# One-head queries kept in memory and filled by DMA; routing spreads on 128 rows

## The chip, the cores and the metric

The kernel runs on one core of a Trainium2 chip. The metric is the time of one execution on the device in microseconds. Of the kernel before there are three runs: 1732.77, 1735.65 and 1738.59 us, median 1735.65.

## What is computed

Eight sequences of 512 tokens with 128 features go through one layer, cut here to what matters:

```
x = x + layernorm(attn_block(layernorm(x)))
x = x + layernorm(expert_block(layernorm(x)))

attn_block(x):                       # 16 heads of 8 features
  xn   = rmsnorm(x)
  keep = the 64 best keys of each query by an index score (4 index heads), causal
  ao   = softmax(q k^T / sqrt(8), only kept keys) v wo
  x    = x + ao
  xn2  = rmsnorm(x)
  out  = x + sum over 4 experts of weight_e * (gelu(xn2 w1_e + b1_e) w2_e + b2_e)   # the best 2 weights

expert_block(h):                     # 8 experts of width 336
  score_e = softmax(h router)_e, kept for the first k experts, k chosen per token by a small network
  out     = sum over experts of score_e * ((silu(h gate_e) * (h up_e)) down_e)
```

Matrix products are done in f32 with a high and a low part (three products: high by high, high by low, low by high).

## The kernel before, in words

The program is one instruction stream for each engine, written out by hand, with semaphores between them. It has two loops over the eight sequences (called batches here).

**First loop** (attention and the four experts). The heads form four groups g of four heads. A head takes 32 partitions: its key strip `k_g` and its query strip `q_g` hold three parts of 8 features each, and row 24 of the strip is 1 in the keys and 0 in the queries. To score one head alone, GpSimd makes `q_m` from `q_g` with all strips but one set to zero (`one_head_each`, L345 to L351: one operation for head 0, L346, and three for the others, L349). That is done twice for each group: once with plain queries (`first_queries`, L359) and once after the shift (`body`, L363).

The order for a group is: TensorE's `max_scores` (L1191: for each row block and pair of heads the mask times `nbig`, L1200, and the scores, L1201), whose maxima VectorE takes, negated, in `row_max` (L790, reduction L795); TensorE transposes these maxima (`shift_transpose`, L1209), ScalarE copies them as four rows `nmT` (L475); TensorE spreads the four rows to 128 partitions with `selnm` (`shift_spread`, L1219); VectorE adds the result to `q_g` (`shift`, L786), so that row 24 of each strip holds the negated maximum; GpSimd makes `q_m` again; and TensorE computes the shifted scores (`soft_scores`, L1243: mask L1227, scores L1228), ScalarE their exponentials (L485), TensorE the sums over values (L1238), and `out_transpose` (L1256) and VectorE's `normalise` (L800) finish the group. Maxima of group g+2 follow the end of group g. `q_m` has two buffers, by g modulo 2.

In the same stage VectorE ranks the index scores of the next batch (`rank_keys`, `rounds`, `pick`) and finishes the batch before (`tail_stats`, `tail_out`: four scalings at L829 and an add at L832). TensorE's 12 products per index block, ScalarE's relus and the next batch's keys and queries stand between the groups by hand.

The experts follow: TensorE's `hidden`, ScalarE's activation in two copies (L534), GpSimd's low part `h_lo` (L383), TensorE's `expert_sum` (L1309). The four routing weights stand in three bf16 parts, 12 rows `wT`, and `expert_spread` (L1319, matmul L1324) spreads one weight to 128 partitions with `esel1`, with 12 rows on either side. `wT` lies in a buffer that the query split uses, and ScalarE waits before its copy (L541).

**Second loop** (the eight experts). For each of 21 blocks n: gate and up products (six matmuls), one spread of the routing scores (`spread`, L1440, matmul L1445) with 24 rows of `esel2` and `wT2`, and three matmuls of `expert_sum` for block n-3. ScalarE does the activation (L614) and the high part (L622), VectorE two products (L1045, L1053), GpSimd the low part (L416). The next batch's normalisation, small network and routing lie between the blocks: on VectorE after blocks 0, 1, 7 and 11 to 15, on TensorE after 6, 8, 10 and 17.

SyncE only loads constants and inputs, and stores the result (L300 to L326).

Of the kernel before, what the change touches and what calls it, by code (L numbers as in the profile page):

```python
# [24 lines left out]
P = 128  # L25
# [25 lines left out]
C_HEAD = C_SPLIT + 9  # L51
C_GW = C_HEAD + R
# [20 lines left out]
def build(nc, x, proj, small1, w1, w2, small2, gate, up, down, cident, cmask, csel, clow, cexp, out):  # L73
    cmask, cexp = cmask.bitcast(BF16), cexp.bitcast(BF16)
    with ExitStack() as ctx:
# [5 lines left out]
        def sig(name, per=1):  # L81
# [42 lines left out]
        badT_ps, badT_ready, qm_ready = sig("badT_ps", NT), sig("badT_ready", NT), sig("qm_ready", 2 * G)  # L124
# [3 lines left out]
        nmT_ps, nmT_ready, shift_ps, qs_ready = sig("nmT_ps", G), sig("nmT_ready", G), sig("shift_ps", G), sig("qs_ready", G)  # L128
# [15 lines left out]
            sig("consts2_in"), sig("staged2_used"), sig("weights2_hi"), sig("weights2_lo"))  # L144
        weights2_in = [sig("weights2_in0"), sig("weights2_in1"), sig("weights2_in2")]
# [35 lines left out]
        selnm = sb("selnm", [R, P], F32R)  # L181
        esel1 = sb("esel1", [3 * E1, E1, P], BF16)
# [46 lines left out]
        wT = kq_u[0:3 * E1, 0, :].bitcast(BF16)[:, 0:T]  # L229
# [15 lines left out]
        esel2 = sb("esel2", [3 * E2, N2, P], BF16)  # L245
# [3 lines left out]
        wT2 = sb("wT2", [3 * E2, 2, T], BF16)  # L249
# [50 lines left out]
        def _(sp):  # L300
# [6 lines left out]
            sp.dma_start(esel1[:, :, :], cexp[0:3 * E1, 0:E1 * P].rearrange("p (e n) -> p e n", e=E1))\  # L307
              .then_inc(consts_in.sem, 16)
            sp.dma_start(scratch[0:R, 4096:4096 + P], csel).then_inc(consts_in.sem, 16)
# [5 lines left out]

            sp.wait_ge(split_done.sem, split_done.at(NB - 1, NSPLIT))
            for n, (src, cols, _, _) in enumerate(SPLIT2):
                sp.dma_start(stage2[:, n, 0:cols], src).then_inc(weights2_in[n].sem, 16)
            sp.wait_ge(xmid_done.sem, NB)
            sp.dma_start(esel2[:, :, :], cexp[0:3 * E2, E1 * P:].rearrange("p (e n) -> p e n", e=N2))\  # L320
# [9 lines left out]
        def _(pool):  # L330
# [5 lines left out]
            pool.wait_ge(filled.sem, 5)  # L336
            nc.gpsimd.memset(v_aug[:, :, :, DH:DH + 1], 1.0).then_inc(filled.sem, 1)
            pool.wait_ge(filled.sem, 6)
            pool.wait_ge(consts_in.sem, 16 * 10)
# [4 lines left out]

            def one_head_each(b, g):  # L345
                nc.gpsimd.tensor_tensor(q_m[:, g % 2, 0, :], q_g[:, g, :].bitcast(F32),  # L346
                                        sm1[:, C_HEAD:C_HEAD + 1].broadcast_to([P, T]), ALU.mult)
                for r in range(1, R):
                    last = nc.gpsimd.tensor_scalar(q_m[:, g % 2, r, :], q_g[:, g, :].bitcast(F32),  # L349
                                                   sm1[:, C_HEAD + r:C_HEAD + r + 1], 1.0, ALU.mult, ALU.mult)  # L350
                last.then_inc(qm_ready.sem, 1)  # L351
# [7 lines left out]
            def first_queries(b, g):  # L359
                pool.wait_ge(split_done.sem, split_done.at(b, HI + G + g + 1))  # L360
                one_head_each(b, g)

            def body(b, tail, ahead, front):  # L363
                for g in range(G):
                    pool.wait_ge(qs_ready.sem, qs_ready.at(b, g + 1))
                    one_head_each(b, g)
# [8 lines left out]
                if ahead:  # L375
                    first_queries(b + 1, 0)
# [8 lines left out]
                if ahead:  # L385
                    move_mask(b + 1)
                    first_queries(b + 1, 1)
# [8 lines left out]
            first_queries(0, 0)  # L396
            first_queries(0, 1)
# [21 lines left out]
            power(rs, ve, NT, var2_ready, 1, rstd2_ready)  # L419
            pool.wait_ge(weights2_hi.sem, len(SPLIT2) + 1)  # L420
# [11 lines left out]
        def _(act):  # L432
# [6 lines left out]
            act.wait_ge(consts_in.sem, 16 * 10)  # L439
            nc.scalar.copy(gw_hi[:, :], sm1[:, C_GW:C_GW + E1]).then_inc(weights_hi.sem, 1)  # L440
            weights_high(1)
            act.wait_ge(filled.sem, 6)
# [54 lines left out]
            def body(b, tail, ahead, front):  # L497
# [31 lines left out]
                for n in range(N1):  # L529
# [55 lines left out]
            act.wait_ge(consts2_in.sem, 16)  # L585

# [9 lines left out]
            def front_weights(b, par):  # L596
                act.wait_ge(wT2_ps.sem, wT2_ps.at(b, 1))
                nc.scalar.copy(wT2[:, par, :], V1b[0:3 * E2, 0:T]).then_inc(wT2_ready.sem, 1)
# [43 lines left out]
        def _(dve):  # L642
# [6 lines left out]
            nc.vector.tensor_copy(selnm[:, :], scratch[0:R, 4096:4096 + P]).then_inc(weights_lo.sem, 1)  # L649
# [184 lines left out]
            def body(b, tail, ahead, front):  # L834
                row_max(b, 0)
                row_max(b, 1)
                for g in range(G):
# [4 lines left out]
                    if g >= 1 and g + 1 < G:  # L842
                        shift(b, g + 1)
# [737 lines left out]
```

## Time and profile before

| | |
|---|---|
| profiled execution, its own time | 1735.55 us |
| span from first to last instruction | 1733.7 us |
| TensorE busy | 1463.8 us (84%) |
| VectorE busy | 1268.2 us (73%) |
| ScalarE busy | 861.7 us (50%) |
| GpSimd busy | 691.8 us (40%) |
| chain that ended last | TensorE 46%, VectorE 30%, issue 12%, GpSimd 6% |
| mean granted TensorE clock | 0.912 of full speed |

The shares are averages over the start (to about 107 us), seven batches of the first loop of 129 to 143 us each and an eighth of 125, a passage of some 30 us, and the second loop (about 1236 to 1732 us, 62 us a batch). A matmul's busy time reaches into that of the next one, so a busy TensorE isn't one at its peak: what a matmul costs is read from the distance of the starts.

### The profile page before, as it was taken

Reading aid. Unit: us, or ns where it says so; the run is one execution under the profiler, and the core shown is the slowest. Engines: PE = TensorE matmul, PEld = TensorE weight load, DVE = VectorE, ACT = ScalarE, POOL = GpSimd, SP = SyncE. Lnnn points to the kernel's source line nnn. Section 1 sums busy time; section 2 is a strip of 40 time slices with the busy share of each in tenths; the row PEclk is TensorE's granted clock in tenths of the full one; section 3 lists DMA queues with packets and bytes.
Section 4 is the critical chain, followed back from the end, with each engine's and each line's share of the span. In section 5 each row is a group of like instructions: output and inputs, shape, how many; then the busy total and the mean of one; then the engine's idle time right before and its main releaser. Section 6 shows DMA issues by size and latency. Waiting matters only on the chain.

```text
span 1733.7 us, 23208 instructions
## 1 busy us (share of the span) xinstructions
PE 1463.8 (84%) x7280; PEld 943.2 (54%) x7280; DVE 1268.2 (73%) x2670; ACT 861.7 (50%) x1486; POOL 691.8 (40%) x645
## 2 busy tenths in 40 slices
PE   3469888878897987888888888877699999999997
PEld 2344564554464465455455555435466666666665
DVE  5977878868877876886987886523766776776674
ACT  3324654753572464465457357336355444545543
POOL 3022353262263244335317227225444444554454
PEclk8579899989988988988999899998799999999999
DMA  3000000000000000000000002000000000000000
GB/s 132 1 1 1 1 1 1 1 1 0 0 0 1 0 0 1 0 0 1 0 0 0 1 1 96 1 1 4 1 1 7 7 1 6 6 1 6 6 7 7
DMA packets 4475, 13.03 MB, mean 8 GB/s; under 512 B 892, under 2 KB 1548, under 8 KB 3748
## 3 DMA queue, kind: packets, MB, share of 16 engines
q1 hardware_dynamic: 4388, 12.08, 1.9%
q8 instruction: 29, 0.48, 0.1%
q14 instruction: 58, 0.48, 0.1%
HBM read 9.99 MB, written 2.10 MB: 7 GB/s over the span
## 4 chain that ended last, share of the span: by engine, by line
PE 46%; DVE 30%; issue 12%; POOL 6%; ACT 3%; DMA 1%; SPq 0%; DVEq 0%; POOLq 0%; ACTq 0%
PE S L1106 6%; DVE sc_sb L774 6%; PE S L1108 5%; PE S L1107 5%; DVE m L772 5%; PE V L1106 5%; DVE nm L795 4%; PE S L1200 4%; DVE sc_sb L760 3%; PE S L1201 3%; POOL h_lo L383 3%; PE V L1108 3%; PE V L1107 3%; PE M L1445 2%; PE S L1227 2%
## 5 line engine op out<-in xcount | busy, mean ns | idle before, releaser
L416 POOL TENSOR_TENSOR h_lo<-hs_sb,h_hi 128x512 fp32r<-128x512 f32 x168 | 218.2, 1299 | 267.2 <-ACT h_hi L622 261.0
L485 ACT ACTIVATE scratch<-S 128x1024 f32<-128x1024 f32 (+3 forms) x256 | 173.3, 703 | 221.3 <-PE S L1228 218.3
L795 DVE TENSOR_REDUCE nm<-S 128x2 f32<-128x256 f32 (+3 forms) x256 | 201.7, 819 | 70.5 <-PE S L1201 57.5
L346 POOL TENSOR_TENSOR q_m<-q_g,sm 128x512 fp32r<-128x512 f32 x64 | 71.0, 1109 | 427.4 <-DVE q_g L788 243.3
L1200 PE MATMUL S<-bad,nbig 128*128 128x384 bf16 (+3 forms) x512 | 169.6, 343 | 55.8 <-DVE nm L795 44.9
L1045 DVE TENSOR_TENSOR gu_sb<-sg_sb,S 128x512 f32<-128x512 f32 x168 | 114.8, 683 | 130.7 <-PE S L1108 88.4
L1201 PE MATMUL S<-k_g,q_m 128*128 128x384 f32 (+3 forms) x512 | 201.2, 480 | 0.0
L383 POOL TENSOR_TENSOR h_lo<-scratch,h_hi 128x512 fp32r<-128x512 f32 x128 | 168.3, 1322 | 76.6 <-ACT scratch L534 73.6
L614 ACT ACTIVATE sg_sb<-S 128x512 f32<-128x512 f32 x168 | 100.5, 598 | 166.0 <-PE S L1108 163.5
L1228 PE MATMUL S<-q_m,k_g 128*128 128x256 f32 (+3 forms) x512 | 182.6, 435 | 0.0
L1227 PE MATMUL S<-badT,nbig 128*128 128x256 bf16 (+3 forms) x512 | 152.1, 312 | 25.3 <-POOL q_m L349 15.2
L622 ACT CAST h_hi<-hs_sb 128x512 fp32r<-128x512 f32 x168 | 103.2, 614 | 75.1 <-DVE hs_sb L1053 73.7
L349 POOL TENSOR_SCALAR q_m<-q_g,sm 128x512 fp32r<-128x512 f32 x192 | 133.7, 711 | 0.0
L772 DVE MAX8 m<-sc_sb 128x8 f32<-128x128 f32 (+3 forms) x256 | 126.3, 493 | 7.6
L1200 PEld LDWEIGHTS S<-bad,nbig 128*128 128x128 bf16 x512 | 53.3, 104 | 133.7 <-DVE nm L795 73.7
L774 DVE MATCH_REPLACE8 sc_sb<-m,sc_sb 128x128 f32<-128x128 f32 (+3 forms) x256 | 121.7, 475 | 0.0
L1053 DVE TENSOR_TENSOR hs_sb<-gu_sb,M 128x512 f32<-128x512 f32 x168 | 115.4, 687 | 6.7
L1227 PEld LDWEIGHTS S<-badT,nbig 128*128 128x128 bf16 x512 | 49.6, 97 | 126.9 <-issue 64.9
L1201 PEld LDWEIGHTS S<-k_g,q_m 128*128 128x128 f32 x512 | 115.8, 229 | 0.2
L534 ACT ACTIVATE h_hi<-S,sm 128x512 fp32r<-128x512 f32 x128 | 88.7, 693 | 40.0 <-PE S L1108 36.8
L1228 PEld LDWEIGHTS S<-q_m,k_g 128*128 128x128 f32 x512 | 102.1, 202 | 0.3
L1238 PE MATMUL V<-scratch,v_aug 128*32 128x512 f32 (+3 forms) x1024 | 92.5, 445 | 0.0
(246 smaller groups left out, 3510.6 us busy)
## 6 DMA issues: line engine op xcount, KB each, us to landing
x_all<-in_x SPq DMA_DIRECT2D x8, 256.0 KB, 2.7
scratch<-in_w SPq DMA_DIRECT2D x2, 1024.0 KB, 6.0
out<-yout SPq DMA_DIRECT2D x8, 256.0 KB, 2.0
stage<-in_gate SPq DMA_DIRECT2D x1, 1344.0 KB, 5.8
stage<-in_up SPq DMA_DIRECT2D x1, 1344.0 KB, 8.7
stage<-in_down SPq DMA_DIRECT2D x1, 1344.0 KB, 11.4
scratch<-in_proj SPq DMA_DIRECT2D x1, 898.0 KB, 5.1
tri<-in_cmask SPq DMA_DIRECT2D x1, 128.0 KB
```

The source lines that it names most:

```text
L383: nc.gpsimd.tensor_tensor(h_lo[:, n % HR, :], h_sb[:, n % HR, :], h_hi[:, n % HR, :].bitcast(F32), ALU.subtract).then_inc(lo_ready.sem, 1)
L416: nc.gpsimd.tensor_tensor(h2_lo[:, r, :], hs_sb[:, r, :], h2_hi[:, r, :].bitcast(F32), ALU.subtract).then_inc(lo2_ready.sem, 1)
L485: nc.scalar.activation(probs[:, e % 4, :, 0:w], S[:, 2 * p:2 * p + 2, 0:w], ACT.Exp, scale=SCALE)\
L772: st.add(nc.vector.max(m8[:, :], sc))
L774: st.add(nc.vector.match_replace(sc, m8[:, :], sc, MARK))
L795: nc.vector.tensor_reduce(nm[:, g, i, 2 * p:2 * p + 2], S[:, 2 * p:2 * p + 2, 0:n_i], AX.X, ALU.max, negate=True).then_inc(max_done.sem, 1)
L1106: nc.tensor.matmul(dst, w_hi, r_hi, start=first, stop=False)
L1107: nc.tensor.matmul(dst, w_hi, r_lo, start=False, stop=False)
L1200: nc.tensor.matmul(S[:, r, 0:n_i], nbig[:, :], bad[:, i, 0:n_i], start=True, stop=False)
L1201: last = nc.tensor.matmul(S[:, r, 0:n_i], q_m[:, g % 2, r, P * i:P * i + P], k_g[:, g, 0:n_i], start=False, stop=True)
L1227: nc.tensor.matmul(S[:, r, 0:w], nbig[:, :], badT[:, j, P * j:T], start=True, stop=False)
L1228: last = nc.tensor.matmul(S[:, r, 0:w], k_g[:, g, P * j:P * j + P], q_m[:, g % 2, r, P * j:T], start=False, stop=True)
```

## The change

- `q_m` is filled with zeros once at the start by GpSimd. For each group SyncE copies the four strips of `q_g` to their places in `q_m` with four DMAs of 64 KB (`own_heads`), once. Strips of the next group with the same buffer are issued when the scores of the group are done; those of the next batch after the scores of groups 2 and 3.
- After `nmT` is there, SyncE writes its four rows to row 24 of each strip with four DMAs of 2 KB (`shift_rows`). `shift_spread`, VectorE's `shift`, `selnm` and all of GpSimd's strips are gone. TensorE waits for the DMAs (`heads_in`, `shift_in`), and before it reuses the bank of the maxima for ScalarE's copy.
- SyncE's loop is written out: its order for a batch is shift rows 0, strips 2, shift rows 1, strips 3, shift rows 2, shift rows 3, and then strips 0 and 1 of the next batch.
- The spreads of the routing weights work on 128 rows: `esel1` and `esel2` have 128 rows with zeros, `wT` lies in `badT`, `wT2` is zeroed once by GpSimd in all 128 rows. ScalarE's wait at L541 is gone.

```
+            def own_heads(b, g):
+                sp.wait_ge(split_done.sem, split_done.at(b, HI + G + g + 1))
+                for r in range(R):
+                    h = slice(32 * r, 32 * r + 32)
+                    sp.dma_start(q_m[h, g % 2, r, :].bitcast(F32), q_g[h, g, :].bitcast(F32)).then_inc(heads_in[g % 2].sem, 16)
+            def shift_rows(b, g):
+                sp.wait_ge(nmT_ready.sem, nmT_ready.at(b, g + 1))
+                for r in range(R):
+                    k = 32 * r + 3 * DH
+                    sp.dma_start(q_m[k:k + 1, g % 2, r, :].bitcast(F32), nmT[r:r + 1, :].bitcast(F32)).then_inc(shift_in[g % 2].sem, 16)
+            def queries(b, ahead):
+                for g in range(G):
+                    shift_rows(b, g)
+                    if g + 2 < G:
+                        sp.wait_ge(exp_ps.sem, exp_ps.at(b, NSTEP * (g + 1)))
+                        own_heads(b, g + 2)
+                if ahead:
+                    for g in range(2):
+                        sp.wait_ge(exp_ps.sem, exp_ps.at(b, NSTEP * (g + 3)))
+                        own_heads(b + 1, g)
...
+            nc.gpsimd.memset(q_m[:, :, :, :].bitcast(F32), 0.0).then_inc(filled.sem, 1)
...
-            def one_head_each(b, g):
-                nc.gpsimd.tensor_tensor(q_m[:, g % 2, 0, :], ...)
-                for r in range(1, R):
-                    last = nc.gpsimd.tensor_scalar(q_m[:, g % 2, r, :], ...)
...
             def body(b, tail, ahead, front):
-                for g in range(G):
-                    pool.wait_ge(qs_ready.sem, qs_ready.at(b, g + 1))
-                    one_head_each(b, g)
-                    if tail and g == 0:
-                        power(rs, ve, NT, var1_ready, var1_ready.at(b - 1, 1), rstd1_ready)
-                    if g + 2 < G:
-                        pool.wait_ge(exp_ps.sem, exp_ps.at(b, NSTEP * (g + 1)))
-                        first_queries(b, g + 2)
+                if tail:
+                    power(rs, ve, NT, var1_ready, var1_ready.at(b - 1, 1), rstd1_ready)
...
-                if ahead:
-                    first_queries(b + 1, 0)
                 for n in range(N1):
...
                     move_mask(b + 1)
-                    first_queries(b + 1, 1)
...
-        esel2 = sb("esel2", [3 * E2, N2, P], BF16)
+        esel2 = sb("esel2", [P, N2, P], BF16)
-        wT2 = sb("wT2", [3 * E2, 2, T], BF16)
+        wT2 = sb("wT2", [P, 2, T], BF16)
-        wT = kq_u[0:3 * E1, 0, :].bitcast(BF16)[:, 0:T]
+        wT = badT[:, 0, :]
...
-                        if ahead:
-                            act.wait_ge(split_done.sem, split_done.at(b + 1, NSPLIT))
                         act.wait_ge(wT_ps.sem, wT_ps.at(b, 1))
-                        nc.scalar.copy(wT, M0b[0:3 * E1, 0:T]).then_inc(wT_ready.sem, 1)
+                        nc.scalar.copy(wT[0:3 * E1], M0b[0:3 * E1, 0:T]).then_inc(wT_ready.sem, 1)
...
-            def shift(b, g):
-                dve.wait_ge(shift_ps.sem, shift_ps.at(b, g + 1))
-                nc.vector.tensor_tensor(q_g[:, g, :], q_g[:, g, :].bitcast(F32), M0, ALU.add).then_inc(qs_ready.sem, 1)
...
             def max_scores(b, g):
-                pe.wait_ge(qm_ready.sem, qm_ready.at(b, QM["plain", g]))
+                pe.wait_ge(heads_in[g % 2].sem, heads_in[g % 2].at(b, 16 * R * (g // 2 + 1)))
...
-            def shift_spread(b, g):
-                pe.wait_ge(nmT_ready.sem, nmT_ready.at(b, g + 1))
-                nc.tensor.matmul(M0, selnm[:, :], nmT[:, :], start=True, stop=True).then_inc(shift_ps.sem, 1)
...
             def soft_scores(b, g):
-                pe.wait_ge(qm_ready.sem, qm_ready.at(b, QM["shifted", g]))
+                pe.wait_ge(shift_in[g % 2].sem, shift_in[g % 2].at(b, 16 * R * (g // 2 + 1)))
...
             def out_transpose(b, g):
                 if g + 1 < G:
-                    pe.wait_ge(qs_ready.sem, qs_ready.at(b, g + 2))
+                    pe.wait_ge(nmT_ready.sem, nmT_ready.at(b, g + 2))
```

## Rows read from the trace of the kernel before

**Rows 1.** Windows of 20 us: busy us of each engine (instructions), granted clock, DMA.
```profile
700.00:720.00 20.00, 17.31 (x104) 9.29 (x103) 16.75 (x35) 7.33 (x14) 5.69 (x8) 0.91 0.00 0
...
760.00:780.00 20.00, 13.84 (x51) 10.80 (x50) 17.22 (x44) 15.29 (x26) 10.83 (x10) 0.78 0.00 0
...
1400.00:1420.00 20.00, 19.59 (x78) 12.38 (x77) 15.52 (x30) 9.20 (x17) 10.88 (x9) 1.00 0.00 1
```

**Rows 2.** Timeline, TensorE in the second loop: start us, us, line, operands.
```profile
1402.26 0.39 PE L1107 MATMUL S<-ht_lo,up_hi 128*128 128x512 f32 x1
1402.49 0.40 PE L1108 MATMUL S<-ht_hi,up_lo 128*128 128x512 f32 x1
1402.82 0.39 PE L1445 MATMUL M<-wT,esel 24*128 24x512 bf16 x1
1403.13 0.51 PE L1106 MATMUL V<-h_hi,down_hi 128*128 128x512 f32 x1
1403.47 0.39 PE L1107 MATMUL V<-h_lo,down_hi 128*128 128x512 f32 x1
```

**Rows 3.** Timeline, TensorE in the attention stage: masks and shifted scores.
```profile
885.98 0.39 PE L1227 MATMUL S<-badT,nbig 128*128 128x512 bf16 x1
886.02 0.58 PE L1228 MATMUL S<-q_m,k_g 128*128 128x512 f32 x1
886.44 0.39 PE L1227 MATMUL S<-badT,nbig 128*128 128x512 bf16 x1
```

**Rows 4.** Timeline, three engines in one batch of the second loop.
```profile
1420.89 0.69 DVE L1045 TENSOR_TENSOR gu_sb<-sg_sb,S 128x512 f32<-128x512 f32 x1 [2.45 <-issue]
...
1461.53 0.60 ACT L614 ACTIVATE sg_sb<-S 128x512 f32<-128x512 f32 x1
...
1472.65 0.18 DVE L694 CAST wp<-ge 128x32 bf16<-128x32 f32 x1
...
1472.88 0.39 PE L1412 MATMUL V<-identb,wp 128*24 128x128 bf16 x4 [0.40 <-DVE wp L694]
```

**Rows 5.** Groups by line and form: busy us, mean ns of one | idle before.
```profile
L349 POOL TENSOR_SCALAR q_m<-q_g,sm 128x512 fp32r<-128x512 f32 x192 | 133.7, 711 | 0.0
...
L346 POOL TENSOR_TENSOR q_m<-q_g,sm 128x512 fp32r<-128x512 f32 x64 | 71.0, 1109 | 427.4 <-DVE q_g L788 243.3 <-PE S L1228 137.5 <-DVE q_g L736 46.6
...
L788 DVE TENSOR_TENSOR q_g<-q_g,M 128x512 fp32r<-128x512 f32 x32 | 21.8, 681 | 24.6 <-PE M L1221 24.6
...
L1221 PE MATMUL M<-nmT,selnm 4*128 4x512 f32 x32 | 15.7, 492 | 0.0
```

**Rows 6.** Timeline, SyncE: issues of the second loop's weights.
```profile
1058.17 0.43 SPq L318 DMA_DIRECT2D stage<-in_up  x1
1058.65 0.43 SPq L318 DMA_DIRECT2D stage<-in_down  x1
```

**Rows 7.** The page's DMA issues: count, KB each, us from issue to landing.
```profile
x_all<-in_x SPq DMA_DIRECT2D x8, 256.0 KB, 2.7
...
out<-yout SPq DMA_DIRECT2D x8, 256.0 KB, 2.0
```

**Rows 8.** Timeline, attention stage of one batch; last row: end of first loop.
```profile
690.67 0.39 PE L1227 MATMUL S<-badT,nbig 128*128 128x512 bf16 x1 [1.48 <-POOL q_m L349]
...
699.47 2.59 DVE L829 TENSOR_SCALAR x<-x,mv,rs 128x128 f32<-128x128 f32 x4
...
702.03 0.23 PE L1200 MATMUL S<-bad,nbig 128*128 128x128 bf16 x1 [0.16 <-POOL q_m L349]
...
1209.52 1.11 DVE L829 TENSOR_SCALAR x<-x,mv,rs 128x128 f32<-128x128 f32 x4 [1.12 <-POOL rs L343]
```

**Rows 9.** Timeline, expert stage of the first loop.
```profile
767.57 0.22 DVE L683 TENSOR_TENSOR cmp<-ge 128x64 f32<-128x64 f32 x1
767.82 0.95 DVE L685 TENSOR_TENSOR cmp<-cmp,low 128x64 f32<-128x64 f32 x1
...
778.91 0.80 PE L1106 MATMUL V<-h_hi,w_hi 128*128 128x512 f32 x1 [3.18 <-POOL h_lo L383]
```

More of the change, by code:

```diff
@@ L50 @@
 C_SPLIT = C_B2 + E1
-C_HEAD = C_SPLIT + 9
-C_GW = C_HEAD + R
+C_GW = C_SPLIT + 9
 N_SMALL1 = C_GW + E1
@@ L70, in at, with build @@
         return b * self.per + n
-def build(nc, x, proj, small1, w1, w2, small2, gate, up, down, cident, cmask, csel, clow, cexp, out):
+def build(nc, x, proj, small1, w1, w2, small2, gate, up, down, cident, cmask, clow, cexp, out):
     cmask, cexp = cmask.bitcast(BF16), cexp.bitcast(BF16)
@@ L314, in _ @@
             sp.dma_start(stage1[:, 0, 0:N1 * D], w2).then_inc(weights_in[0].sem, 16)
+            def own_heads(b, g):
[18 more added lines that the diff above has]
+                        own_heads(b + 1, g)
+            sp.wait_ge(filled.sem, 7)
+            own_heads(0, 0)
+            own_heads(0, 1)
+            for b in range(NB - 1):
+                queries(b, True)
             sp.wait_ge(split_done.sem, split_done.at(NB - 1, NSPLIT))
@@ L318, in _ @@
                 sp.dma_start(stage2[:, n, 0:cols], src).then_inc(weights2_in[n].sem, 16)
+            queries(NB - 1, False)
             sp.wait_ge(xmid_done.sem, NB)
-            sp.dma_start(esel2[:, :, :], cexp[0:3 * E2, E1 * P:].rearrange("p (e n) -> p e n", e=N2))\
+            sp.dma_start(esel2[:, :, :], cexp[:, E1 * P:].rearrange("p (e n) -> p e n", e=N2))\
               .then_inc(consts2_in.sem, 16)
@@ L585, in _ @@
             act.wait_ge(consts2_in.sem, 16)
+            act.wait_ge(wT2_zero.sem, 1)
             def front_route(b):
@@ L597, in front_weights @@
                 act.wait_ge(wT2_ps.sem, wT2_ps.at(b, 1))
-                nc.scalar.copy(wT2[:, par, :], V1b[0:3 * E2, 0:T]).then_inc(wT2_ready.sem, 1)
+                nc.scalar.copy(wT2[0:3 * E2, par, :], V1b[0:3 * E2, 0:T]).then_inc(wT2_ready.sem, 1)
             def end(b):
@@ L796, in row_max @@
                                                 negate=True).then_inc(max_done.sem, 1)
-                        if g == 1 and (i, p) == (2, 1):
-                            shift(b, 0)
             def normalise(b, g):
@@ L841, in body @@
                         tail_stats()
-                    if g >= 1 and g + 1 < G:
-                        shift(b, g + 1)
                     if ahead and g < G - 1:
                         pick(b + 1, g)
-                    if g == 0:
-                        shift(b, 1)
                     if tail and g == 0:
@@ L1186, in banks_free @@
                     pe.wait_ge(badT_ready.sem, badT_ready.at(b, NT))
-            QM = {("plain", 0): 1, ("plain", 1): 2, ("shifted", 0): 3, ("plain", 2): 4, ("shifted", 1): 5, ("plain", 3): 6,
-                  ("shifted", 2): 7, ("shifted", 3): 8}
             def max_scores(b, g):
-                pe.wait_ge(qm_ready.sem, qm_ready.at(b, QM["plain", g]))
+                pe.wait_ge(heads_in[g % 2].sem, heads_in[g % 2].at(b, 16 * R * (g // 2 + 1)))
                 for i in range(NT):
@@ L1205, in max_scores @@
                             shift_transpose(b, 0)
-                        elif g == 1 and (i, p) == (2, 1):
-                            shift_spread(b, 0)
             def shift_transpose(b, g):
                 if g == 1:
-                    pe.wait_ge(qs_ready.sem, qs_ready.at(b, g))
+                    pe.wait_ge(nmT_ready.sem, nmT_ready.at(b, g))
                 elif g >= 2:
@@ L1251, in soft_scores @@
                         values(b, g, j - 1)
-                    if j == 2 and g < G - 1:
-                        shift_spread(b, g + 1)
                 values(b, g, NT - 1)
@@ L1365, in x_front @@
                 index_keys(b)
-            pe.wait_ge(consts_in.sem, 16 * 10)
+            pe.wait_ge(consts_in.sem, 16 * 9)
             pe.wait_ge(staged_used.sem, 1)
-            pe.wait_ge(weights_lo.sem, 2)
-            pe.wait_ge(filled.sem, 6)
+            pe.wait_ge(weights_lo.sem, 1)
+            pe.wait_ge(filled.sem, 7)
             x_front(0)
@@ L1517, in _layouts @@
                             sign(part < 2, q_lo), one(q_lo), one(rows < 0)], 1)
-    heads = np.concatenate([one(np.arange(P) // 32 == r) for r in range(R)], 1)
     small1 = pad(P, N_SMALL1,
-                 [(0, C_WO, at("wo")), (0, C_HEAD, heads), (0, C_NW1, col(at("norm1_w"))), (0, C_NW2, col(at("norm2_w"))),
+                 [(0, C_WO, at("wo")), (0, C_NW1, col(at("norm1_w"))), (0, C_NW2, col(at("norm2_w"))),
                     (0, C_B1, np.transpose(np.reshape(at("b1"), (N1, P)))), (0, C_B2, np.transpose(at("b2"))),
@@ L1549, in _constants @@
     masks = bf16_bits(np.stack([tri, np.float32(CAUSAL) * tri, third]))
-    sel = np.zeros((R, P), np.float32)
-    for r in range(R):
-        sel[r, 32 * r + 3 * DH] = 1.0
     low = [(np.arange(e)[None, :] < np.arange(e)[:, None]).astype(np.float32).reshape(1, -1) for e in (E1, E2)]
     low = np.tile(np.concatenate(low, 1), (P, 1))
-    spread = np.zeros((3 * E2, E1 * P + N2 * P), np.float32)
+    spread = np.zeros((P, E1 * P + N2 * P), np.float32)
     for k in range(3):
@@ L1560, in _constants @@
             spread[E2 * k + e, E1 * P + I2 * e:E1 * P + I2 * (e + 1)] = 1.0
-    return {"cident": eye, "cmask": masks, "csel": sel, "clow": low, "cexp": bf16_bits(spread)}
+    return {"cident": eye, "cmask": masks, "clow": low, "cexp": bf16_bits(spread)}
 def kernel(**inputs):
```

35 lines of the change are left out of this document (13 added, 22 removed).

## The prediction

> **What bounds the kernel now.** I read the span by windows first: the reader is to see that the second loop (from about 1236 us) keeps TensorE busy for 19.6 to 20 of every 20 us at full granted clock, while in the attention stage VectorE (16.8) and TensorE (17.3) share the time [rows 1]. So the two halves need different arguments. In the second loop I then read TensorE's own order of instructions: the distance between starts is what a matmul costs there, since the busy times overlap. In the attention stage I read who waits for whom around the query strips.
>
> **Second loop: 168 spreads (L1445).** Plain f32 matmuls of 512 columns start 0.23 us apart (1402.26, 1402.49). Around the 24-row spread the three distances are 0.33, 0.31 and 0.34, in sum 0.98 where three plain ones take 0.69: 0.29 extra for each spread [rows 2]. Is it the change of type (bf16 between f32) or the few rows? In the attention stage a bf16 mask matmul with 128 rows alternates with an f32 one, and a pair takes 0.46 (885.98 to 886.44), 0.23 each [rows 3]. So the change of type is free, and the few rows remain as the cause; on 128 rows I take 0.
>
> 21 spreads in each of 8 batches, 168, by 0.29 are 48.7 us, the upper end. Not all comes out. From block 12 to block 17 of each batch the next batch's routing is a chain of other engines: ScalarE's activation of block 13 at 1461.53, held by table loads for the routing's exponential, VectorE's ranks up to its cast at 1472.65, and TensorE already waits 0.40 for that cast at its transposes [rows 4]. A faster TensorE only waits longer: six of 21 blocks, 1.7 us a batch, are lost. In blocks 0 to 8 VectorE has the extra norm work. It works without a pause after its start at 1420.89, which the loop's end delays in every second batch (2.45 us idle to "issue") [rows 4]; by its positions TensorE would run into it by 1.6 us in those batches and by 0.4 in the others, 1.0 on average. Left: 21 x 0.29 = 6.1, less 1.7, less 1.0, is 3.4 for each of batches 0 to 6, and 5.7 for the last, which prepares no next batch: 24 + 6 = 30 us. Ends: 48.7 above, 20 below.
>
> The Trainium skill speaks against this part: its page "TensorE: Matmul & The Clock Gate", sections "LDWEIGHTS (loading the stationary operand)" and "Why this matters for your kernels", says that the time follows the columns and that a matmul with 32 rows takes as long as one with 128. By that rule the second loop gains nothing; it is the first rival below.
>
> **Attention stage.** Removed per group of heads: GpSimd's strips, one operation of 1.11 and three of 0.71 us (3.24), twice; the 4-row spread on TensorE (mean 0.49 busy, about 0.42 in its order); VectorE's add of 0.68 [rows 5]. GpSimd is far from being the bound, so its 205 us count only where somebody waits, or where it slows VectorE. Added: SyncE issues four strips per group, once, and four single rows. The price comes from its other transfers: issues lie 0.48 us apart (1058.17 to 1058.65) [rows 6], and 256 KB land 2.0 to 2.7 us after the issue [rows 7]. Four are 3 x 0.48 + 2.0 to 2.7 = 3.4 to 4.1 us; I take 3.8. No row shows a transfer from memory on the core to the same memory. Bounds: 2.0, one landing alone; above, four landings one after the other, 4 x 2.3 = 9.2. I take staggered issues: SyncE goes on to its next transfer 0.48 us after the last one, and a single landing is the nearest row. SyncE's order matters too: the strips of group g+2 stand behind the end of group g's scores, and the shift rows of group g+1 behind these strips. They then land some 5.5 us after those scores, while the group that needs them starts about 12 us after them, so that queue costs nothing here.
>
> One batch, at its four places:
> - Start of group 0's scores: TensorE waits 1.48 us for the shifted strips at 690.67 [rows 8]. The rows leave about 3.8 us after the negated maxima are transposed and land as the other work ends: the wait goes, and with it the spread ahead of it. Next is VectorE.
> - Group 0 to group 2's maxima: VectorE loses two adds (1.36). Its four scalings take 2.59 us at 699.47, beside GpSimd's strips, and 1.11 at 1209.52, where GpSimd is idle [rows 8]; the residual add behind them is slowed likewise, some 0.6. In sum VectorE is 3.5 us earlier. But the strips now land 3.8 us after the last score where GpSimd took 3.24, and TensorE already waited 0.16 there (702.03) [rows 8]. Of 3.5 I keep 2.9, the wait of the first place included: the first reduction of group 2 stands on both.
> - Group 1 to group 3's maxima: VectorE gains 1.4, TensorE 0.4 and loses 0.6 to the strips; I keep 1.1.
> - Groups 2 and 3: VectorE's add, 0.7.
>
> That is 4.7 us for batches 1 to 6, 28 in all; the first batch, which has no normalisation of an earlier one, 3.2; the last, where no ranking of a next batch fills VectorE and TensorE's waits for strips at four places count, 4.1. Sum 35 us.
>
> **Expert stage of the first loop.** GpSimd no longer makes the next batch's strips ahead of its first low part. They slow a rank product of VectorE to 0.95 us (767.82), where the one of the same shape before it takes 0.22 (767.57), and TensorE waits 3.18 us for GpSimd at 778.91, which itself waits for VectorE's statistics behind those comparisons [rows 9]. I take 1.1 us. The four 12-row spreads have the same distances, but ScalarE is nearly full in these blocks (two activations and a copy each), so I take half of each, 0.15, in sum 0.6. 1.7 x 7 + 0.6 = 12.5 us. The wait that ScalarE loses (for all of the next batch's assembled queries) costs nothing now: they are done before its copy in the batch that I followed.
>
> **Costed at nothing.** The zero fill of the queries (4096 columns at the start, GpSimd idle until the first constants are in); the fill of the second routing tile (between two operations of GpSimd that wait for others; 0.9 us if it meets VectorE's normalisation); the larger constant for the second loop (688 KB by its shape), issued some 7 us before it is first needed.
>
> **Sum.** 30 + 35 + 12.5 = 78 us. The profiled execution took 1735.55 us (span 1733.7, 1.85 around it), 0.1 from the median of the runs, so 1735.5 - 78 = 1657 us.
>
> **Rivals.**
> 1. The few rows are not the cause: the spread is held by something that stays (its place between other instructions, say). For it: no row shows this spread with 128 rows. Against it: [rows 3]. It takes back 30 and some 5 of the expert stage: 1692 us. Chance 0.08. The rule of the Trainium skill quoted above leads to the same.
> 2. The attention stage does not follow: another wait takes each place (VectorE's ranking, exponentials, or a TensorE that falls to 1.2 GHz in the new gaps). For it: VectorE is already 84% busy there [rows 1]. Then only 30 and half of 12.5 are left: 1699 us. Chance 0.12.
> 3. The slower side: the strips land one after the other, in 9.2 us. Place: the maxima of groups 2 and 3 (16 times) and the first scores of each batch (8 times) wait for them, 5.4 us more each than in my sum: 24 x 5.4 = 130, so 1787 us. It decides against the change from 78 / 24 = 3.3 us more, a landing of 7.1 us. Against it: single landings of 2.0 to 2.7. Chance 0.08. The Trainium skill's page "DMA: Bandwidth & Descriptors", section "Rules for kernel authors", leans to this side: transfers to different parts of the partitions share the same 16 engines and go one after the other, and under 64 KB one pays mostly overhead.
> 4. More than the sum: shorter gaps keep the granted clock up in the expert stage (0.78 in the window from 760 us [rows 1]). About 25 us more: 1632 us. Chance 0.05.
>
> **How the numbers follow.** The forecast has 0.67; its own range is 1634 to 1688 (the ends of the second loop, and a landing 1 us off at 24 places). To leave out no more than 2 in 10 with its tails, the range reaches to rivals 1, 2 and 4: 1630 to 1700. Faster by over 0.3% (about what a measurement of this kernel can tell from no change): all but rival 3 and a remainder of 0.02 in which several terms fail, 0.90; within 0.3% 0.02, that remainder; slower 0.08.
>
> **What would show it.** Right: distances of 0.23 around L1445's successor and blocks of 2.32 us instead of 2.61 in blocks 0 to 11, none shorter in 12 to 17; the four scalings at 1.1 us; SyncE's strips 0.48 us apart, landed in 3.4 to 4.1; GpSimd near 490 us busy. Wrong: spreads still 0.3 us from their neighbours (rival 1); TensorE waiting for SyncE's transfers for more than 1 us at each group's maxima (rival 3); the first reduction of group 2 no earlier after the start of a batch than now (rival 2).

## The result, and the profile after

| | before | after |
|---|---|---|
| median of the runs | 1734.21 us (4 runs, 1729.93 to 1738.59) | 1659.66 us (4 runs, 1656.69 to 1668.41) |
| ratio, 95% interval | | 0.9578 (0.9535 to 0.9622) |
| profiled execution, its own time | 1735.55 us | 1659.24 us |
| span | 1733.7 us | 1657.4 us |

The change makes the kernel 4.2% faster. Forecast were 1657 us; between the two profiled executions lie 76.3 us where the sum had 78.

The page of the changed kernel (busy us of each engine, the chain that ended last, the DMA issues with KB each and us to landing):

```profile
span 1657.4 us, 23055 instructions
PE 1389.7 (84%) x7248; PEld 932.2 (56%) x7248; DVE 1225.0 (74%) x2637; ACT 858.9 (52%) x1486; POOL 497.7 (30%) x391
PE 38%; DVE 34%; issue 12%; ACT 6%; POOL 5%; DMA 2%; SPq 2%; DVEq 1%; POOLq 0%; ACTq 0%
q_m<-q_g SPq DMA_DIRECT2D x128, 64.0 KB, 2.0
q_m<-nmT SPq DMA_DIRECT2D x128, 2.0 KB, 1.7
```

GpSimd is at 498 us busy (forecast near 490), TensorE lost 74 and VectorE 43. A single strip lands 2.0 us after its issue, a shift row 1.7. How this falls to the stages is not on the page; I took it from the starts of instructions in the timelines. The attention stage runs from the first mask of the maxima to the end of the last value product; the expert stage from there to the next batch's first mask (for the last batch, to the first spread of the second loop); the second loop from its first spread to its last. Sums over the eight batches, in us:

| profiled execution of | attention | expert | second loop |
|---|---|---|---|
| before | 646.5 | 484.2 | 481.4 |
| after | 607.9 | 477.6 | 451.1 |
| gain | 38.6 | 6.6 | 30.3 |
| forecast | 35 | 12.5 | 30 |

(0.6 more lies ahead of the first batch, 0.2 behind the last spread.)

**Second loop.** Timeline of TensorE around one spread, the counterpart of [rows 2]:

```profile
1481.06 0.39 PE L1104 MATMUL S<-ht_lo,up_hi 128*128 128x512 f32 x1
1481.28 0.40 PE L1105 MATMUL S<-ht_hi,up_lo 128*128 128x512 f32 x1
1481.52 0.39 PE L1431 MATMUL M<-wT,esel 128*128 128x512 bf16 x1
1481.56 0.58 PE L1103 MATMUL V<-h_hi,down_hi 128*128 128x512 f32 x1
1481.98 0.39 PE L1104 MATMUL V<-h_lo,down_hi 128*128 128x512 f32 x1
```

Read the starts, not the busy times: 0.24, 0.04 and 0.42 us, in sum 0.70, against 0.98 with 24 rows. The spread's own busy time is 0.39 either way; the extra stood in the distances beside it. The rule of the Trainium skill that the prediction weighed (page "TensorE: Matmul & The Clock Gate", as quoted there) agrees with the busy times and not with the distances, and the distances decide.

**Attention stage.** Timelines of SyncE, VectorE and TensorE at the end of group 0 in the same batch as [rows 8]:

```profile
669.61 2.43 SPq L320 DMA_DIRECT2D q_m<-q_g  x4
...
670.60 1.11 DVE L830 TENSOR_SCALAR x<-x,mv,rs 128x128 f32<-128x128 f32 x4
...
671.88 0.69 DVE L833 TENSOR_TENSOR x_all<-x_all,x 128x512 f32 x1 [0.17 <-DVE x L830]
...
673.49 0.23 PE L1194 MATMUL S<-bad,nbig 128*128 128x128 bf16 x1 [0.80 <-DMA q_m<-q_g]
```

VectorE's four scalings take 1.11 us where they took 2.59. TensorE, which waited 0.16 here, now waits 0.80: the last of the four strips is there 3.88 us after the first issue. The waits of TensorE in the first loop (us in total, times, longest):

```profile
PE S L1194 <- DVE nm L798: 26.3, 58, 1.8
...
PE V L1103 <- POOL h_lo L394: 16.1, 8, 3.0
...
PE S L1194 <- DMA q_m<-q_g: 12.2, 16, 1.7
...
PE S L1215 <- DMA q_m<-nmT: 0.5, 1, 0.5
```

The strips are waited for at 16 places, the maxima of groups 2 and 3, 0.8 us each; the shift rows at one. The wait for GpSimd's shifted strips, 1.48 us in [rows 8], is gone.

A second wait went that the prediction did not show. In the kernel before, TensorE stood 1.47 us at the second row block of group 2's maxima, for VectorE's reductions (1.47 in batches 2 to 6); in the changed kernel it goes on after 0.15:

```profile
704.41 0.28 PE L1200 MATMUL S<-bad,nbig 128*128 128x256 bf16 x1 [1.47 <-DVE nm L795]
```

```profile
674.54 0.28 PE L1194 MATMUL S<-bad,nbig 128*128 128x256 bf16 x1
```

From the first mask of these maxima to the scores of group 1 it was 9.2 us in this batch, at a granted clock of 0.82, and is 6.8 at 1.00.

**A pause that the prediction had not seen.** At the start of batches 2 to 5 VectorE goes back to the head of its loop. Both kernels have a first pause of 3.1 us there. The kernel before had a second one, after its first reduction, though TensorE had delivered the next pair long before:

```profile
671.64 0.42 DVE L795 TENSOR_REDUCE nm<-S 128x2 f32<-128x256 f32 x1 [3.10 <-issue]
674.13 1.02 DVE L795 TENSOR_REDUCE nm<-S 128x2 f32<-128x256 f32 x2 [2.06 <-PE S L1201]
```

In the changed kernel both reductions come at once:

```profile
645.93 0.76 DVE L798 TENSOR_REDUCE nm<-S 128x2 f32<-128x256 f32 x2 [3.12 <-PE S L1195]
647.51 0.69 DVE L798 TENSOR_REDUCE nm<-S 128x2 f32<-128x512 f32 x1 [0.83 <-PE S L1195]
```

In these four batches the maxima of group 1 started 12.7 us after the batch's first mask in the kernel before; they start 10.9, 11.2, 10.3 and 11.6 us after it in the changed one: 6.8 of the 38.6 us.

### The profile page after: what moved, and what is told of

It is laid out like the page before. It is cut to its first block, busy times and chain, and to the rows that moved or that the text cites. A ratio compares the mean times of both kernels' runs of the same rounds, so it can differ in the third digit from the quotient of the medians.

```text
span 1657.4 us, 23055 instructions
## 1 busy us (share of the span) xinstructions
PE 1389.7 (84%) x7248; PEld 932.2 (56%) x7248; DVE 1225.0 (74%) x2637; ACT 858.9 (52%) x1486; POOL 497.7 (30%) x391
## 4 chain that ended last, share of the span: by engine, by line
PE 38%; DVE 34%; issue 12%; ACT 6%; POOL 5%; DMA 2%; SPq 2%; DVEq 1%; POOLq 0%; ACTq 0%
DVE sc_sb L781 5%; DVE nm L798 5%; PE S L1194 5%; DVE m L779 4%; PE S L1195 4%; PE S L1103 3%; PE S L1105 3%; PE S L1104 3%; DVE sc_sb L767 3%; POOL h_lo L394 3%; PE S L1215 2%; PE V L1103 2%; DVE gu_sb L1042 2%; PE S L1216 2%; PE V L1226 2%
## 5 line engine op out<-in xcount | busy, mean ns | idle before, releaser
L386 POOL TENSOR_TENSOR ve<-ms,rms_eps 128x4 f32<-128x4 f32 x8 | 4.2, 520 | 504.5 <-ACT aoT L528 504.5
L1103 PE MATMUL V<-h_hi,down_hi 128*128 128x512 f32 x168 | 99.1, 590 | 1.0 <-POOL h_lo L424 1.0
```

The costliest lines, as they stand in the source:

```text
L1103: nc.tensor.matmul(dst, w_hi, r_hi, start=first, stop=False)
```

## The experiments

### The two parts alone

The spreads on 128 rows in the kernel before (tiles, constant and zero fill as in the change):

```
-        esel2 = sb("esel2", [3 * E2, N2, P], BF16)
+        esel2 = sb("esel2", [P, N2, P], BF16)
```

> The kernel before with one part of the change alone: both routing spreads on 128 rows, the rest (strips and shift rows) as before. Theory (few rows cost 0.29 us a spread): blocks of the second loop 2.32 us instead of 2.61 outside the blocks that wait for routing, 30 us there and 0 to 5 us at the four spreads of the expert stage: 1699 to 1704 us against 1734. Rival (the rows are not the cause, the second loop gained through something else): 1734 us, with blocks still at 2.61.

Measured: 1704.92 us, ratio 0.9811 (0.9793 to 0.9829). Second loop 454.5 us (26.9 less); attention 645.4 and expert stage 482.5, 1.1 and 1.7 less.

The queries alone:

```
-  nc.tensor.matmul(M[:, n % 2, :], esel2[:, n, :], wT2[:, par, :], ...)
+  nc.tensor.matmul(M[:, n % 2, :], esel2[0:3 * E2, n, :], wT2[0:3 * E2, par, :], ...)
```

(and the same for `esel1` and `wT` with 12 rows)

> The changed kernel with its spreads read on 24 and 12 rows again (the tiles stay, only the matmuls take fewer rows), so the change to the queries stands alone. Theory (the two parts add up): 30 to 35 us above the changed kernel, 1690 to 1695 us, all of it in the second loop and at the expert stage; the attention stage of each batch as short as in the changed kernel. Rival (rows are not the cause): 1660 us.

Measured: 1688.85 us, ratio 0.9732 (0.9704 to 0.9761). Second loop 484.3 us, as before; attention 606.4; expert stage 471.8, not longer than in the changed kernel but shorter. So the rows are the cause in the second loop, the queries that of the attention stage, and the two add up there. That 128 rows help in the first loop is not shown: one run gives 1.7 us, the other 5.8 the other way. In the eight profiled kernels whose expert stage is the same code it sums to 473 to 481 us (5.7 us taken off where the passage to the second loop was caught, see below), so a term under 8 us cannot be read there.

### How many rows

```
-  nc.tensor.matmul(M[:, n % 2, :], esel2[:, n, :], wT2[:, par, :], ...)
+  nc.tensor.matmul(M[:, n % 2, :], esel2[0:32, n, :], wT2[0:32, par, :], ...)    # and 0:64
```

> The changed kernel with the spreads of the second loop read on 32 rows instead of 128 (8 of them zeros; the four spreads of the first loop stay on 128). Theory A (any spread on less than all rows costs 0.29 us between 128-row products): blocks of 2.61 us, 30 us in all, 1690 us. Theory B (it is the odd number 24 that costs, 32 is a whole part of the array): blocks of 2.32 us, 1660 us.

> As the run with 32 rows, with 64. Theory A (any number below 128 costs the same): blocks of 2.61 us, 1690 us. Theory C (the cost falls with the rows left out, 0.29 x 64 / 104 = 0.18 us): blocks of 2.50 us, 168 x 0.18 less what hides, about 1678 us. Theory B: 1660 us.

Measured: 1692.62 us with 32 rows and 1693.80 with 64, ratios 0.9753 (0.9717 to 0.9789) and 0.9745 (0.9699 to 0.9791). TensorE around a spread, with 32 rows:

```profile
1480.50 0.40 PE L1104 MATMUL S<-ht_lo,up_hi 128*128 128x512 f32 x1
1480.73 0.39 PE L1105 MATMUL S<-ht_hi,up_lo 128*128 128x512 f32 x1
1481.06 0.39 PE L1431 MATMUL M<-wT,esel 32*128 32x512 bf16 x1
1481.37 0.51 PE L1103 MATMUL V<-h_hi,down_hi 128*128 128x512 f32 x1
1481.71 0.39 PE L1104 MATMUL V<-h_lo,down_hi 128*128 128x512 f32 x1
```

and with 64:

```profile
1480.95 0.40 PE L1105 MATMUL S<-ht_hi,up_lo 128*128 128x512 f32 x1
1481.28 0.39 PE L1431 MATMUL M<-wT,esel 64*128 64x512 bf16 x1
1481.60 0.50 PE L1103 MATMUL V<-h_hi,down_hi 128*128 128x512 f32 x1
1481.93 0.40 PE L1104 MATMUL V<-h_lo,down_hi 128*128 128x512 f32 x1
```

Both have 0.98 us from the product ahead of the spread to the second one behind it, as with 24 rows. So the cost does not grow with the rows left out (theory A). That it is paid for going from 128 rows to another number and back, and not for each product with few rows, is seen where two of these stand side by side, in the small network of the changed kernel:

```profile
1217.30 0.25 PE L1105 MATMUL V<-ra_hi,ht_lo 128*128 128x8 f32 x1
1217.48 0.27 PE L1391 MATMUL V<-sm,ah_sb 64*128 64x6 f32 x1
1217.61 0.25 PE L1391 MATMUL V<-sm,ah_sb 64*128 64x6 f32 x1
1217.79 0.27 PE L1103 MATMUL V<-ra_hi,ht_hi 128*128 128x8 f32 x1
```

From 128 rows to 64 it takes 0.18 us, from 64 to 64 0.13, and back to 128 0.18; among the products on 128 rows beside them the distances are 0.11 to 0.13. With these few columns a change costs some 0.05 us, less than in the second loop. The Trainium skill's page "TensorEngine Tiling (Array Packing)", section "Tiling Modes", has a rule for this: a change of the tiling mode, and 64 and 32 rows are modes of their own, empties the engine first. The trace agrees, with 0.28 us for the way there and back; by that rule the prediction's price of 0.29 is one of switching, not of few rows.

### VectorE's second pause

```
+            for k in range(5):
+                nc.vector.tensor_copy(fill5[:, k:k + 1], sm1[:, k:k + 1])     # ahead of the loop
```

> The changed kernel with five tiny copies on VectorE ahead of its first loop, as many instructions as the change took away there; nothing waits for them. Open point: in batches 2 to 5 the kernel before had a second pause of 2.1 us on VectorE after the first reduction of a batch (the first pause, 3.1 us, is in both), and the changed kernel has none. Theory (the pause hangs on where VectorE's instructions lie, not on what the change removed): the second pause is back after the first reduction in batches 2 to 5, and the time is 4 x 1.7 = 7 us longer, 1667 us. Rival (the pause came from GpSimd's strips or from the removed work): no second pause, 1660 us.

Measured: 1667.05 us, ratio 0.959 (0.9574 to 0.9606). VectorE at the start of a batch:

```profile
650.43 0.42 DVE L801 TENSOR_REDUCE nm<-S 128x2 f32<-128x256 f32 x1 [3.10 <-PE S L1198]
653.01 1.02 DVE L801 TENSOR_REDUCE nm<-S 128x2 f32<-128x256 f32 x2 [2.15 <-issue]
```

The second pause is back, with nothing else changed, in batches 2 to 5, and the maxima of group 1 start 12.3 to 12.7 us after the first mask of the batch. It hangs on where VectorE's instructions lie. The attention stage is 7.8 us longer, 6.2 of it at these four places. That the total also fits (7.4) is partly chance: this execution lost 5.7 more at the passage between the loops (below) and gained 5.0 elsewhere in the expert stage, and the interval takes in the changed kernel's ratio. The Trainium skill's page "Runtime: NRT & Kernel Launch", section "Instruction fetch mechanics", says that a branch to code that is no longer loaded waits for its block to be fetched. The traces agree: around the head of batch 4 the DMA view has three packets on an instruction queue, in the kernel before (668 to 676 us) and in the changed one (642.9 to 650 us):

```profile
q14 instruction: 3, 0.02, 0.8%
```

```profile
q14 instruction: 3, 0.02, 1.1%
```

In the kernel before, the first two start 1.4 and 4.0 us after the first mask, and the two pauses end at 3.3 and 5.8. Behind the first masks of batches 6 and 7, where VectorE does not pause, there are none. Which engine's code the packets hold the rows do not say.

### GpSimd beside VectorE

The operations of the strips again at their old places in GpSimd's order (`strips`), on weights and into `h_lo`, which nobody reads at that time. They wait for other semaphores than the old ones did, so some run earlier:

```
+                for g in range(G):
+                    pool.wait_ge(nmT_ready.sem, nmT_ready.at(b, g + 1))
+                    strips(b, k)
+                    ...
+                    if g + 2 < G:
+                        pool.wait_ge(exp_ps.sem, exp_ps.at(b, NSTEP * (g + 1)))
+                        strips(b, k)
```

> The changed kernel with GpSimd's strips of the kernel before done again at the same places (as many operations, same shapes), but on constants and into a tile that nobody reads at that time: GpSimd's work is back, nobody waits for it. Theory (GpSimd's work slows VectorE beside it): VectorE's four scalings back from 1.1 to 2.6 us, its rank product beside the strips at 0.95, and 2 us a batch in the attention stage and 1 in the expert stage, 7 batches, 21 us: 1681 us. Rival (in the attention stage only the waits counted, so the gain came from the strips no longer standing in the chain): under 5 us more, 1660 to 1665 us.

Measured: 1692.66 us, ratio 0.9756 (0.9726 to 0.9786), more than the theory had. VectorE's scalings are slow again, as a group of the first loop shows (busy us, mean ns of one):

```profile
L859 DVE TENSOR_SCALAR x<-x,mv,rs 128x128 f32<-128x128 f32 x28 | 16.7, 659 | 1.1 <-POOL rs L375 1.1
```

659 ns each against 341 in the changed kernel. TensorE again waits for the reductions at the second row block of group 2's maxima, 0.8 to 1.6 us in batches 1 to 6:

```profile
692.79 0.28 PE L1223 MATMUL S<-bad,nbig 128*128 128x256 bf16 x1 [1.64 <-DVE nm L827]
```

From the first mask of group 1's maxima to the end of the attention stage these six batches are 0.8 to 2.5 us longer than in the changed kernel, 1.8 on average, about the theory's 2. The whole stage is only 5.0 us longer, because in this execution the starts of the batches were 3.8 us shorter and the last batch 2.1; the total alone would have hidden the effect.

The expert stage is 27.0 us longer (5.7 of it the passage). There the strips missed the rank product, still at 226 ns, and met VectorE's normalised rows: the first strips of the next batch run 9.3 us after the end of the attention stage, where those of the kernel before, which waited for their queries, ran at 15.7. TensorE waits 28.9 us for the rows where it waited 13.6.

```profile
PE M L1138 <- DVE xm L889: 28.9, 8, 4.4
```

So in the attention stage GpSimd beside VectorE costs what the theory had, and in the expert stage this run prices strips at another place than the old one.

### Who makes the strips

Strips by GpSimd again, but one set only; shift rows by DMA as in the change:

```
-                        own_heads(b, g + 2)                      # SyncE
+                    pool.wait_ge(exp_ps.sem, exp_ps.at(b, NSTEP * (g + 1)))
+                    first_queries(b, g + 2)                      # GpSimd
```

> The changed kernel with its strips made by GpSimd, once for each group and where the kernel before made the plain ones; the shift rows still by DMA. So the strips change hands alone. Theory A (what paid was that the second set of strips, the spread and VectorE's add went; who makes the one set left matters little): TensorE's waits at the maxima of groups 2 and 3 shrink from 0.8 to about 0.2 us (16 places, 9 us less), the attention stage loses 1 us a batch to GpSimd beside VectorE, and the expert stage 1 to 2 us a batch: 1660 to 1672 us. Theory B (GpSimd off the strips is the gain): half of the way back or more, 1680 us and above.

Measured: 1665.38 us, ratio 0.9581 (0.9542 to 0.9621): theory A. Attention is 601.4 us, 6.5 less than with DMA strips, 5.9 of it in the first and the last batch, though the scalings take 2.31 us again:

```profile
673.18 2.31 DVE L832 TENSOR_SCALAR x<-x,mv,rs 128x128 f32<-128x128 f32 x4
```

In batches 1 to 6 two effects nearly cancel: TensorE waits for VectorE's reductions 1.0 to 1.1 us again at the second row block of group 2's maxima, and the maxima of groups 2 and 3 no longer wait for landings. The expert stage is 17.1 longer (5.7 of it the passage), and TensorE waits for GpSimd's low parts 23.8 us against 16.1. So the gain in the attention stage stays when GpSimd makes one set; what paid there was that the second set of strips, the spread and VectorE's add went (no run tells these three apart), because the shift became one row of the strip. The DMA for the strips gains nothing there by itself; its gain is at the expert stage.

### What a landing costs

A second transfer of 64 KB ahead of each strip:

```
+                    sp.dma_start(out[4 * (g % 2) + r][h], q_g[h, g, :]...).then_inc(heads_in[g % 2].sem, 16)
                     sp.dma_start(q_m[h, g % 2, r, :].bitcast(F32), q_g[h, g, :].bitcast(F32)).then_inc(heads_in[g % 2].sem, 16)
```

> The changed kernel with a second transfer of 64 KB (the same strip, to the output's memory, overwritten later) issued ahead of each strip, and TensorE waits for both. Theory (transfers overlap, a landing is the last issue plus 2 us): the last strip is issued 1.9 us later and lands 5.8 us after the last score instead of 3.9; the waits of 0.8 us at 16 places become 2.7, 25 to 31 us in all, the first scores of a batch don't wait: 1685 to 1691 us. Rival (one after the other, 2 us each): landing at 16 us, over 10 us more at 16 places: above 1820 us.

Measured: 1706.54 us, ratio 0.9828 (0.9786 to 0.987), 47 us more than the changed kernel by the medians, 45 between the profiled executions.

```profile
PE S L1195 <- DMA q_m<-q_g: 44.2, 16, 3.7
```

```profile
698.11 0.23 PE L1195 MATMUL S<-bad,nbig 128*128 128x128 bf16 x1 [2.81 <-DMA q_m<-q_g]
```

The waits are 2.76 us on average, as the overlapping transfers had it (2.7), and far from 10; one after the other is out. But the waits grew by 32 us in sum and the attention stage by 44. In the 8 us behind these waits TensorE's granted clock is 0.59 to 0.79, where the changed kernel has 1.00 at the same places in all batches but the last, and the stretches up to the next scores are 15 us longer; each wait costs some 0.95 us more than itself there (the starts of the batches were 3 us shorter in this execution). One such window (us, busy us of five engines, granted clock, DMA):

```profile
698.00:706.00 8.00, 7.43 (x34) 4.33 (x34) 5.64 (x8) 0.00 (x0) 0.00 (x0) 0.79 0.01 1
```

### A wait for each pair, and a second queue

```
-                pe.wait_ge(heads_in[g % 2].sem, heads_in[g % 2].at(b, 16 * R * (g // 2 + 1)))
+                        if i == 0:
+                            pe.wait_ge(heads_in[g % 2][p].sem, heads_in[g % 2][p].at(b, 32 * (g // 2 + 1)))
```

> The changed kernel with a semaphore for each pair of strips: TensorE starts the maxima of a group when the first two strips are there, and waits for the other two ahead of the second pair. Theory (the wait of 0.8 us at 16 places is on the path): the first pair lands 1 us earlier, so the waits nearly go: 8 to 12 us less, 1648 to 1652 us. Rival (VectorE, not the strips, sets the maxima there): no change, 1660 us.

Measured: 1648.03 us, ratio 0.9489 (0.9441 to 0.9537), faster than both kernels. Attention is 598.5 us, 9.4 less. TensorE's waits for strips fall from 12.2 to 7.4 us; those that are left stand ahead of the second pair of group 2, 0.4 to 0.6 us and once 2.4, and in the last batch:

```profile
PE S L1195 <- DMA q_m<-q_g: 7.4, 11, 2.4
```

With strips 2 and 3 of groups 2 and 3 issued by ScalarE ahead of its last exponential:

> As the run with a semaphore for each pair, and strips 2 and 3 of groups 2 and 3 are issued by ScalarE, ahead of its last exponential, so that the two pairs leave side by side. Theory: every strip of these groups lands 2.5 to 3 us after the last score; 2 to 5 us less than with the pair semaphores alone, 1645 to 1650 us. Rival (the two issues, some 0.4 us each on ScalarE, delay the last exponential, which the group's end waits for): 16 x 0.8 = 13 us more than with the pair semaphores alone.

Measured: 1672.11 us, ratio 0.9612 (0.9569 to 0.9655): the rival, and dearer than its 13 us, 24 more than with the pair semaphores alone (21 of them in the attention stage). The strips are waited for no longer, but TensorE now waits for ScalarE's late exponentials at the same 16 places, 1.3 us each and not 0.8, a wait that is not among those of the changed kernel:

```profile
PE V L1232 <- ACT scratch L499: 20.9, 16, 1.4
```

### The passage between the loops

In some executions a VectorE operation of 136 columns takes 5.93 us, here in the run by pairs:

```profile
1158.06 5.93 DVE L1081 TENSOR_TENSOR ra_lo<-sm,ra_hi 128x136 fp32r<-128x136 f32 x1
```

and in the changed kernel 0.28:

```profile
1172.25 0.28 DVE L1081 TENSOR_TENSOR ra_lo<-sm,ra_hi 128x136 fp32r<-128x136 f32 x1
```

In both it starts 1.9 us after GpSimd's subtraction of 2688 columns, which runs for 7.7 to 7.9 us. In the six traces with 5.93 us it ends 0.15 us behind that subtraction; in the kernel before, the changed one and four others it is done in 0.28 to 0.29 in the midst of it. What decides between the two is not shown. Holding the subtraction back:

```
             pool.wait_ge(weights2_hi.sem, len(SPLIT2) + 1)
+            pool.wait_ge(hT_ready.sem, 1)
```

> The kernel with a semaphore for each pair of strips, and GpSimd's subtraction of 2688 columns between the loops waits for VectorE's first split of the second loop. Theory (in the run by pairs a VectorE operation of 136 columns took 5.9 us beside this subtraction, 0.3 us without it, and TensorE waited 18.4 us there against 12.7): 5.6 us less, 1642 us. Rival (the subtraction is needed early and now becomes late, or another VectorE operation is caught): no change, 1648 us, or more.

Measured: 1648.00 us, ratio 0.9484 (0.9438 to 0.9529): no change. The operation takes 0.28 us and TensorE's wait there falls from 18.4 to 12.7 us, as the theory had it:

```profile
PE V L1110 <- DVE ra_lo L1082: 12.7, 1, 12.7
```

But the second loop is 5.9 us longer (454.3 against 448.4), 2.8 of it in its first batch, where the granted clock is 0.90 and 0.83 in the first two windows of 20 us against 0.97 and 0.91. Whether the earlier start causes the lower clock is not settled: among the other kernels with 128 rows, the spreads alone and the second queue show the same slow start (a first batch of 58.1 us, as here), both without the long operation; but the changed kernel and the doubled strips, also without it, took 55.1 and 54.0, and the four kernels with it 54.9 to 56.4.

## Why the sum was right, and which of its steps were not

**The second loop, 30 us: 30.3.** The argument of [rows 2, 3], that the change of type is free and the few rows are not, held: blocks of 2.32 us, as forecast. So rival 1 falls, by the run with the spreads alone. The losses were of the size forecast and in part elsewhere: blocks 12 to 17 of a batch take 16.6 us before and after, so all of their 1.7 is lost; but blocks 12 to 15 did become shorter, 2.32 each, and 16 and 17 gave it back (3.13 for 2.61 and 4.22 for 3.61). "None shorter in 12 to 17" was wrong as a sign, right as a sum. Blocks 0 to 11 gain 2.7 of 3.5, where I had taken 2.5. "Distances of 0.23" was wrong too: they are 0.24, 0.04 and 0.42, and only their sum is that of three plain ones.

**The attention stage, 35 us: 38.6, of which 6.8 are the second pause.** The pause was no part of the sum; that the total is so near owes something to luck. Without it the first batch gives 3.2 as forecast, batches 1 to 6 give 27.4 (28), and the last 1.1, where I had 4.1: there TensorE waited 1.66 us for strips twice, and its granted clock was 0.63 and 0.61 over the 8 us behind. These two batches vary: in the four kernels with the queries alone, 32 and 64 rows and five copies, the last gains 3.2 to 3.8 and the first 4.2 to 4.3.

In the batch followed (its first mask at 642.94) the scores of group 0 start 4.1 us earlier after the first mask, those of group 1 5.6, of group 2 6.5, of group 3 7.4, and the end 7.4. The sum to the scores of group 1 was forecast as 2.9; it is 5.6 with 2.4 from the pause. What follows gives 0.9, 0.9 and nothing where I had 1.1 and 0.7. The reason given for the 2.9, that VectorE, freed of GpSimd, is earlier and passes this on, held: TensorE's wait of 1.47 us for the reductions went, and it comes back with GpSimd's idle strips. What was wrong is the place. The first reduction of group 2 is 2.1 us earlier without the pause and not 2.9, as the strips hold its mask back; the rest comes at the reductions behind it, where TensorE's clock now stays up. The strip's landing came out as taken, 3.88 us for 3.8, by two errors that cancel: SyncE needs 0.61 us for a strip and not 0.48, and a landing is 2.0 and not up to 2.7. The wait of 0.8 where 0.16 stood is the 0.6 that I had set against VectorE's gain.

**The expert stage, 12.5 us: 6.6.** The term that was mis-sized, as far as the runs show, is the one of the four 12-row spreads, 0.6 a batch: with 128 rows TensorE's waits for ScalarE at these 32 spreads grew from 11.5 to 16.9 us (17.2 in the run with the spreads alone), so by an estimate with the second loop's 0.29, 32 x 0.29 = 9.3 us, more than half went into them, and no run shows the rest. GpSimd's early strips, 1.1 for each of seven batches, fit: strips made by GpSimd cost the expert stage 11.4 us beside the passage in the run that brings one set back, and TensorE's wait for the first low part fell by 4.6 in all. But the stage's sum varies by 8 us between kernels with the same code, so neither term is measured by the 6.6. And I took one batch for all: the gain is 1.5 to 1.9 in batches 2 to 4 and 6, and 0.5 or less, or negative, in the others.

**The rivals.** The attention stage did follow (rival 2 out). The strips land staggered (rival 3 out): even with twice as many transfers the waits were 2.8 us, not 5.4 more. Its break-even of 3.3 us more at a place comes out about right, but by luck: waits 2.0 us longer took 45 of the 76 us, at 16 places and not 24, and with the lower clock behind them. The clock staying up in the expert stage (rival 4) did not bring its 25 us: the mean is 0.918 where it was 0.912.

## What to carry to other kernels

Read what a small product costs from the distances around it, not from its busy time, and give it the row count of its neighbours, with zeros, when it stands between full ones. When an addition to an operand moves into a spare row of a matmul, count what the chain no longer has (a spread, an add, a second copy) ahead of which engine makes the copy: that was most of the gain in the attention stage here, and the transfers cost as long as one semaphore held the first pair back for the last. A semaphore for each part that can be used alone is worth more than a second queue on an engine that is itself in the chain.

## What the runs showed of the hardware that was not expected

- A spread on 24, 32 or 64 rows between products of 128 costs the same 0.28 to 0.29 us more than one on 128; a second product on 64 rows directly behind the first costs nothing more.
- Five small copies ahead of a loop brought back a pause of 2.1 us on VectorE at the head of four of its passes, after a first one of 3.1 us that stays; packets on an instruction queue fall into these pauses.
- Behind waits of 2.4 to 3.7 us TensorE's granted clock was 0.59 to 0.79 over the next 8 us, at all 16 places; behind waits of 0.8 it was 1.00, behind two of 1.66 it was 0.63 and 0.61.
- VectorE's operation of 136 columns, started 1.5 to 1.9 us into GpSimd's subtraction of 2688, took 5.93 us in six traces, to the subtraction's end, and 0.28 to 0.29 in six others; four scalings took 2.3 to 3.2 us beside GpSimd's strips and 1.11 alone.
